# Six fields instead of seven in the rows of a pair table, with one field summed from four where it is read

**Profiler page.** The page is one execution under the profiler, slowest core; times in us unless marked ns, Lnnn a source line. Parts: engine busy times, 40 slices in busy tenths (PEclk is TensorE's granted clock), DMA queues, the critical chain, the costliest instruction groups (busy, mean ns, idle before and its releaser), DMA issues. The chain is left out here.

```text
span 12478.2 us, 166418 instructions
## 1 busy us (share of the span) xinstructions
PE 9528.9 (76%) x37162; PEld 5826.8 (47%) x37163; DVE 4904.4 (39%) x18947; ACT 1738.6 (14%) x4396; POOL 9055.0 (73%) x8539
## 2 busy tenths in 40 slices
PE   5777777788787777655555666599997999889997
PEld 3544444322475555433444444445444444445554
DVE  3333333455443333333334444433333333334443
ACT  1111111122220000000000111011110000012221
POOL 1888888877537777677776777677776777767776
PEclk6555555677898888777777788799998999989998
DMA  9999999899995555344434555488885888667775
GB/s 306 227 221 221 221 220 221 145 116 114 178 222 120 121 122 118 92 109 110 108 96 125 142 144 140 132 250 255 254 253 161 254 253 253 211 192 236 233 235 149
DMA packets 2799424, 2271.86 MB, mean 182 GB/s; under 512 B 1207763, under 2 KB 2561360, under 8 KB 2799094
## 3 DMA queue, kind: packets, MB, share of 16 engines
q1 hardware_dynamic: 2309900, 1584.66, 42.7%
q0 software_dynamic: 457536, 669.34, 27.5%
q10 hardware_dynamic: 31722, 15.04, 0.4%
HBM read 1536.88 MB, written 760.24 MB: 184 GB/s over the span
## 5 line engine op out<-in xcount | busy, mean ns | idle before, releaser
L1766 PE MATMUL bank<-work 128*128 128x512 f32 x4704 | 2142.6, 599 | 157.4 <-DMA work<-t_pairs 108.3
L1141 POOL DMA_INDIRECT ring<-t_types,stage x1692 | 1602.8, 947 | 659.3 <-issue 505.4
L1093 POOL DMA_INDIRECT t_sums<-ring,stage x1124 | 1746.0, 1553 | 431.3 <-issue 255.7
L2365 DVE TENSOR_TENSOR acc<-acc,bank 128x128 f32 x1686 | 483.4, 287 | 3810.5 <-PE bank L1786 3707.2
L1786 PE MATMUL bank<-ring 128*128 128x128 f32 x6768 | 1082.9, 310 | 610.2 <-DMA ring<-t_x,stage 294.5
L1786 PEld LDWEIGHTS bank<-ring 128*128 128x128 f32 x6768 | 978.6, 218 | 982.4 <-issue 475.3
L1141 POOL DMA_INDIRECT ring<-t_x,stage x1128 | 1081.4, 959 | 383.6 <-issue 342.1
L1766 PEld LDWEIGHTS bank<-work 128*128 128x128 f32 x4704 | 854.8, 192 | 1033.7 <-issue 896.1
L2388 DVE TENSOR_SCALAR ring<-iota_f,meta_low 128x128 f32<-128x128 f32 x4496 | 1017.9, 307 | 1.8 <-DVE acc L2403 1.3
L1141 POOL DMA_INDIRECT more_rows<-t_types,stage x840 | 827.5, 985 | 255.9 <-issue 253.2
L1641 PE MATMUL bank<-aux 128*128 128x128 f32 x2248 | 527.2, 410 | 554.1 <-ACT aux L1267 553.7
(11 more groups left out here) (402 smaller groups left out, 14541.8 us busy)
## 6 DMA issues: line engine op xcount, KB each, us to landing
work<-t_pairs SPq DMA_DIRECT2D x588, 1024.0 KB
t_pairs<-acc SPq DMA_DIRECT2D x560, 640.0 KB
work<-t_pairs SPq DMA_DIRECT2D x588, 256.0 KB
t_types<-work SPq DMA_DIRECT2D x208, 512.0 KB, 7.3
work<-t_types SPq DMA_DIRECT2D x294, 256.0 KB
aux<-t_pairs SPq DMA_DIRECT2D x196, 256.0 KB, 7.2
work<-t_x SPq DMA_DIRECT2D x110, 256.0 KB
ring<-t_types,stage POOLq DMA_INDIRECT x1692
```

Of the source, the lines that this page charges most:

```text
L1093: pool.indirect_dma_start(TAB[k], bass.IndirectOffsetOnAxis(ap=stage[:, u:u + 1], axis=0), msg[:, u, :], None, compute_op=ALU.add).then_in ...
L1141: pool.indirect_dma_start(gathered[par][u], None, table, bass.IndirectOffsetOnAxis(ap=stage[:, par * U + u:par * U + u + 1], axis=0)).then ...
L1766: mm = pe.matmul(o, dense_t[:, tile, k_ * D:(k_ + 1) * D], dense_b[:, half, :, k_ * HALF:(k_ + 1) * HALF], start=first and k_ == 0, stop=e ...
L2365: v.tensor_tensor(into, into, bank[q][:, 0:P], ALU.add).then_inc(added, 1)
```

**Timings so far.**

- median of 3 runs: 12483.27 us (12476.25 to 12498.45)
- the profiled execution, and its span: 12479.75 us, 12478.2 us
- busy share of the span: TensorE, GpSimd, VectorE, ScalarE: 76%, 73%, 39%, 14%
- first stretch (scatter and zeroing): to about 2290 us
- second stretch (pair rows): about 2290 to 3280 us
- first gather pass: about 3700 to 5100 us
- last three gather passes: about 7900 us to the end
- zeroing stores of the pair tables: 560 of 640 KB
- loads of one field of a unit / of four fields: 588 of 256 KB / 588 of 1024 KB

**Computes.**

```python
def L0(x):   # self-loops count zero; weights squared
    wx = x @ W.T + b
    vals = where(row != col, edge_values, 0) ** 2
    return wx * segment_sum(vals[:, None] * wx[col], row)
def L1(x):   # every edge counts once: plain sums over the edges
    msg = concat([x[row], edge_attr], 1) @ W1 + b1
    agg = segment_sum(msg, col)
    return concat([x, agg], 1) @ W2 + b2
def L2(x):   # twice, with relu between: sums by edge weight
    w = edge_weight / max(deg, 1e-12)[dst]
    agg = segment_sum(w[:, None] * x[src], dst) / max(deg, 1)[:, None]
    return agg @ Wl.T + x @ Wr.T
def L3(x):   # three steps: sums by edge type (four types), then a GRU
    for _ in range(3):
        t = einsum('nd,kod->kno', h, W_et) + b_et[:, None, :]
        h = gru(segment_sum(t[etypes, src], dst), h)
```

**Modification.** The plain counts lose their field in the table: rows have six fields (1536 bytes) instead of seven (1792). The one-hot row in SBUF keeps a seventh field at its end, which the matmul of the edge attributes still reads. In phase 1 a unit's load now brings the four fields by type, into two buffers instead of six; VectorE adds them in two instructions, and TensorE takes the sum. The load of a unit waits for the sum of the unit two before it, and is issued one place ahead instead of three.

```diff
@@ -75,9 +75,10 @@
 FIRST_PLAIN = 2 * (LEAD + 2)
 TAIL_STEPS = 3
 ROWS = NPAD + GN
-FULL = KT + 3
+FULL = KT + 2
 ROW = FULL * HALF
-F_ONE, F_W, F_W0 = KT, KT + 1, KT + 2
+WIDE = ROW + HALF
+F_W, F_W0, F_ONE = KT, KT + 1, KT + 2
 PAIRS = ST * P * NB
 PAIR_LEN = (PAIRS + HS * P) * ROW
 ZEROS = (SURE - 1) * NQ
@@ -216,6 +217,7 @@
         b0_row = work[0:1, 15 * GN:16 * GN]
         dense_b = work[:, 0:NH * KT * GN].rearrange("p (s b c) -> p s b c", s=NH, c=KT * HALF)
         dense_w = work[:, 0:NH * TILES * GN].rearrange("p (s b c) -> p s b c", s=NH * TILES, c=HALF)
+        dense_s = work[:, 9 * GN:11 * GN].rearrange("p (s b c) -> p s b c", s=NH, c=HALF)
         dense_t = work[:, 8 * GN:11 * GN].rearrange("p (s f) -> p s f", s=TILES)
         dense_x = work[:, 8 * GN:8 * GN + TILES * D].rearrange("p (s f) -> p s f", s=TILES)
         gathered = [[msg[:, u, :] for u in range(U)],
@@ -261,13 +263,13 @@
         rows_to = place(aux, 5 * MB + NQ * D + U, U)
         hm_low, hm_at, hm_key = (place(acc, GN + i * HC, HC + (HN - HC) * (i == 2)) for i in range(3))
         hm_three = place(acc, GN + 2 * HC + HN, 3 * HC)
-        hm_ones, hm_w, hm_w0 = (hm_three.rearrange("p (c i) -> p c i", i=3)[:, :, i] for i in range(3))
+        hm_w, hm_w0, hm_ones = (hm_three.rearrange("p (c i) -> p c i", i=3)[:, :, i] for i in range(3))
         pair_out = place(acc, GN + 5 * HC + HN, HB * K * ROW, by=ROW)
         key_line = place(acc, GN + 5 * HC + HN + HB * K * ROW, HB * GE, by=GE)[0:1, :, :]
         hot_row = place(acc, GN + 5 * HC + HN + HB * K * ROW + HB * GE, HN, I32)[0:1, :]
-        pair_hot = place(work, 0, 2 * HB * ROW, by=ROW)
-        pair_eqs = place(work, 2 * HB * ROW, 2 * HB * P, by=P)
-        hot_rec = place(work, 2 * HB * (ROW + P), K * HB * (DE + 1), by=DE + 1)
+        pair_hot = place(work, 0, 2 * HB * WIDE, by=WIDE)
+        pair_eqs = place(work, 2 * HB * WIDE, 2 * HB * P, by=P)
+        hot_rec = place(work, 2 * HB * (WIDE + P), K * HB * (DE + 1), by=DE + 1)
         hot_feat = place(aux, 0, HOT)
         mix_in = place(aux, HOT, 2 * A * BLOCKS * HALF, by=BLOCKS * HALF)
         mix_t = place(aux, HOT + 2 * A * BLOCKS * HALF, TR * BLOCKS * HALF, by=BLOCKS * HALF)
@@ -370,6 +372,7 @@
         mix_turned = sem("mix_turned")
         mix_kept = sem("mix_kept")
         mix_done = sem("mix_done")
+        types_halved, types_summed, types_before = mix_kept, mix_done, ST
         lines_out = sem("lines_out")
         dense_in = [sem("dense_in0"), sem("dense_in1"), attr_out, lines_out, weights_in, zeros_out]
         dense_before = [0, 0, 32, 16, 16 * WEIGHT_DMAS, 16 * NH * ZEROS]
@@ -733,13 +736,16 @@
                 half, tile = c % NH, c // NH
                 unit = p * (NH * TILES) + ((ph - 1) * UNITS + c)
                 at = bass.ds((p * TILES + tile) * P, P)
-                if ph > 3:
+                if ph == 1:
+                    if not isinstance(unit, int) or unit > 1:
+                        sp.wait_ge(types_summed, unit + (types_before - 1))
+                    sp.dma_start(dense_b[:, half, :, :], PAIR_BLOCKS[half][at, :, 0:KT * HALF]).then_inc(dense_in[c], 16)
+                elif ph > 3:
                     wait(sp, dense_done, unit - 1)
                     sp.dma_start(dense_b[:, half, :, :], PAIR_BLOCKS[half][at, :, 0:KT * HALF]).then_inc(dense_in[c], 16)
                 else:
-                    field = (F_ONE if ph == 1 else F_W) * HALF
                     wait(sp, dense_done, unit + (1 - NH * TILES) if not isinstance(p, int) else max(unit + (1 - NH * TILES), (ph - 1) * UNITS))
-                    sp.dma_start(dense_w[:, c, :, :], PAIR_BLOCKS[half][at, :, field:field + HALF]).then_inc(dense_in[c], 16)
+                    sp.dma_start(dense_w[:, c, :, :], PAIR_BLOCKS[half][at, :, F_W * HALF:(F_W + 1) * HALF]).then_inc(dense_in[c], 16)
                 if half == 0:
                     if ph < 4:
                         wait(sp, dense_done, unit - 4 if not isinstance(p, int) else max(unit - 4, (ph - 1) * UNITS))
@@ -776,11 +782,12 @@
                                 unit_rows(ph, table, p, a * TILES + i)

                         def next_unit(i):
-                            if a == 0:
-                                if TILES + i < units:
-                                    unit_rows(ph, table, p, TILES + i)
+                            c = a * TILES + i + 1
+                            if c < NH * TILES:
+                                if c < units:
+                                    unit_rows(ph, table, p, c)
                             elif not isinstance(p, int) or p < LEAD:
-                                unit_rows(ph, table, p + 1, i)
+                                unit_rows(ph, table, p + 1, 0)
                         if ph == 1:
                             features_in(p * 2 + a, next_unit)
                         else:
@@ -791,8 +798,7 @@
                     if late is not None and not (isinstance(p, int) and p < 2):
                         late(p - 2)
                 if ph == 1:
-                    for i in range(TILES):
-                        unit_rows(ph, table, 0, i)
+                    unit_rows(ph, table, 0, 0)
                 pairs_of_turns(sp, body)
                 if late is not None:
                     late(LEAD)
@@ -1690,7 +1696,7 @@
                             pe.wait_ge(hot_kept, hot_chunk(j, k - 1, s, ticks))
                             pe.wait_ge(hot_feat_added, hot_chunk(j, k - 1, s, ticks))
                         pe.wait_ge(hot_pairs, hot_chunk(j, k, s, ticks))
-                        pe.matmul(o[:, 0:ROW], pair_eqs[:, r, :], pair_hot[:, r, :], start=True, stop=True)
+                        pe.matmul(o[:, 0:ROW], pair_eqs[:, r, :], pair_hot[:, r, 0:ROW], start=True, stop=True)
                         if s == 0:
                             pe.wait_ge(hot_attr_in[k], j * (HB * 16) + streams * 16)
                         pe.matmul(o[0:DE + 1, ROW:ROW + HALF], hot_rec[:, k * HB + s, :],
@@ -1759,14 +1765,18 @@
                     loads = LEAD + (tile < ST - LEAD * TILES)
                     if half == 0:
                         pe.wait_ge(dense_x_in[tile], p * 16 + ((ph - 1) * loads * 16 + 16))
-                    pe.wait_ge(dense_in[c], p * 16 + ((ph - 1) * loads * 16 + (dense_before[c] + 16)))
+                    if ph == 1:
+                        pe.wait_ge(types_summed, p * (NH * TILES) + (types_before + c + 1))
+                    else:
+                        pe.wait_ge(dense_in[c], p * 16 + ((ph - 1) * loads * 16 + (dense_before[c] + 16)))
                     o = bank[4 + half].rearrange("p (b c) -> p b c", c=HALF)
                     if ph > 3:
                         for k_ in range(KT):
                             mm = pe.matmul(o, dense_t[:, tile, k_ * D:(k_ + 1) * D], dense_b[:, half, :, k_ * HALF:(k_ + 1) * HALF],
                                            start=first and k_ == 0, stop=end and k_ == KT - 1)
                     else:
-                        mm = pe.matmul(o, dense_x[:, tile, :], dense_w[:, c, :, :], start=first, stop=end)
+                        mm = pe.matmul(o, dense_x[:, tile, :], dense_s[:, half, :, :] if ph == 1 else dense_w[:, c, :, :],
+                                       start=first, stop=end)
                     mm.then_inc(dense_done, 1)

                 def turn(t, par, pair, block=None, part=None, places=parts):
@@ -2315,7 +2325,7 @@
                             v.wait_ge(hot_prod, hot_chunk(j, k - 2, s, ticks))
                         v.tensor_scalar(pair_hot[:, r, 0:KT * HALF], iota_w[:, :], cols(hm_at, j + c, 1), None, ALU.is_equal,
                                         ALU.bypass)
-                        v.scalar_tensor_tensor(out=pair_hot[:, r, KT * HALF:ROW].rearrange("p (i c) -> p i c", c=HALF),
+                        v.scalar_tensor_tensor(out=pair_hot[:, r, KT * HALF:WIDE].rearrange("p (i c) -> p i c", c=HALF),
                                                in0=iota_w[:, 0:HALF].rearrange("p (a c) -> p a c", a=1).to_broadcast([P, 3, HALF]),
                                                scalar=cols(hm_low, j + c, 1),
                                                in1=cols(hm_three, j * 3 + 3 * c, 3).rearrange("p (i a) -> p i a", a=1).to_broadcast([P, 3, HALF]),
@@ -2376,26 +2386,50 @@
                 def nodes(t):
                     return slot_regs(mybir.EngineType.DVE, base_row, t, NPAD - P)

-                def turn(t, first=False, part=None, places=parts):
+                def type_sum(p, c):
+
+                    half, unit = c % NH, p * (NH * TILES) + c
+                    by_type = dense_b[:, half, :, :]
+                    v.wait_ge(dense_in[c], p * 16 + (dense_before[c] + 16))
+                    v.tensor_tensor(by_type[:, :, 0:2 * HALF], by_type[:, :, 0:2 * HALF], by_type[:, :, 2 * HALF:4 * HALF],
+                                    ALU.add).then_inc(types_halved, 1)
+                    v.wait_ge(types_halved, unit + (types_before + 1))
```

(47 more changed lines are left out.)

**Forecast.** GpSimd was taken to pace the first stretch and first gather pass, with TensorE nearly full in the second stretch; 15 + 65 - 20 = 60 us less gave 12423 us, range 12330 to 12520.

**After the run.** The kernel now needs 0.89% more time.

The changed kernel took 12607.41 us (median of 4, 12594.19 to 12635.7) beside 12490.86 us of the kernel before (median of 4): a ratio of 1.0089, 95% interval 1.0077 to 1.0101. It is slower by about 0.9%. Its profiled execution has a span of 12592.6 us, 114.4 us more than the 12478.2 us before.

A forecast was written before the change was run, and what follows sets the result against it.

The forecast's parts named there:

- The first stretch: Up to about 2290 us, pair table zeroed during edge-sum scatters: GpSimd paces it, not DMA; 15 us less.
- The second stretch: Pair rows made and scattered: TensorE nearly full, product narrowed from 448 to 384 columns; 65 us less.
- in proportion: Second stretch: matmul time falls with columns, 103 ns each, 206 ns per scatter, 91 us over 440 before other waits.
- The first pass: First gather pass: paced by GpSimd, 190 of 250 us busy, as in the second pass; 20 us charged.
- VectorE's additions fit into its idle time: First gather pass: additions take at most 3.3 us a unit, 10 us per 20.3 us turn, with VectorE 36% busy.
- DMA takes the additional load: First gather pass: DMA at 0.51 takes 147 MB more, as unit loads grow from 256 KB to 1 MB.
- The rival: First gather pass: late loads stop VectorE, 2.5 us a turn, 165 us over 66, ending at 12570 us; slower 0.19.

**Why the prediction was wrong.**

The forecast was 60 us less; the kernel lost 117 us by its medians (12607.41 for 12490.86), 114.4 us by the two profiled spans. The main cause is that VectorE's new additions take both operands from SBUF and so hold up GpSimd, which sets the pace of the first gather pass. That pass went from 1428.4 to 1516.7 us. With the additions cut to one of the eight blocks of a unit, and with all loads whole, it took 1422.7 us and the kernel 12517.93 us; with the additions whole and one operand of each taken from PSUM, 1420.2 us and 12515.07 us (the kernel before, measured beside these two, took 12501.96 us).

- **The first stretch, in which the pair tables are zeroed while edge sums are scattered: GpSimd, not the DMA engines, sets the pace, so the smaller table is worth little (15 us).** Right in the pace. Traffic fell from 223 to 196 GB/s, and the last scatter of edge sums began at 2363.3 us instead of 2363.6. The 15 us were not there: the 55.1 us of GpSimd's idle time put down to landings (68.8 us after) were not waits that less traffic shortens, as the idle time ahead of a scatter stayed at 0.3 us.
- **The second stretch, in which the pair rows are made: the pair product gets 64 columns narrower, 103 ns less in each matmul in proportion, 65 us less in all.** Wrong, in the step "in proportion": a matmul went from 720 to 695 ns on the average, and the stretch from 919.1 to 932.7 us. At one clock the columns do save time (53 ns at 2.4 GHz, 106 ns at 1.2 GHz), but fewer of the matmuls ran at 2.4 GHz, 59% for 70%: the granted clock went from 0.77 to 0.71, and TensorE's busy time per chunk stayed at 2.01 us. With the product back at 448 columns and all else as changed, the clock was 0.76 and the stretch 920.4 us; at 320 columns, in one execution, the clock was 0.50 and the stretch 999.0 us. Four kernels with 384 columns took 933 to 950 us. The Trainium skill, in "TensorE: Matmul & The Clock Gate" (Part 1: The HAM clock gate), says that the default state is the throttled one and that activity releases it. The order of 0.77, 0.71 and 0.50 as the product shrinks agrees with that, but the busy time that the profile counts for TensorE does not fall in that order (694.50, 687.41 and 759.38 of the same 800 us). What in TensorE's work lets the clock fall was not tried and stays open.
- **The first pass: GpSimd paces it.** Right: between 3800 and 4900 us it waits for 2 us on ScalarE, and otherwise only the 0.30 us of issue ahead of each gather.
- **VectorE's additions fit into its idle time, so the pass costs 20 us.** This is the step that failed. They do fit: 1.21 + 0.69 = 1.90 us a unit, less than the 3.3 us that the forecast allowed, and VectorE went from 36% to 59% busy (426.75 and 706.42 of 1200 us). But idle time of one engine is not free when its work slows the engine that paces. Over the pass a gather took 973 ns on the average before and 1054 ns after; 81 ns times 1114 gathers is 90 us, and the pass grew by 88.3 us, not by 20.
- **DMA takes the additional load, given as 147 MB.** Right in substance: with the loads cut back to a quarter and the additions whole, the pass was no faster (1538.2 us). (The 196 loads bring 768 KB more each, which is 154 MB by the measure of the forecast's other volumes.)
- **The rival: loads that arrive late stop VectorE, and the kernel ends at 12570 us.** Near in time, but not by its mechanism, so its nearness is luck. VectorE waited 61.6 us in all for 196 units, and when it waited longer (with the additions cut to an eighth, 71 us for 40 between 3800 and 4900 us) the pass was faster.

That two operands in SBUF make the difference is shown by the exchange of one of them alone. The Trainium skill, in "SBUF — State Buffer" (SBUF: two separate sides), states a mechanism for it: VectorE and GpSimd share one pair of ports to SBUF as an exclusive lock for a whole instruction, which the first to start gets, and which VectorE takes in a 2-port mode or, against a GpSimd operation that reads SBUF, with two SBUF inputs. The same section says that GpSimd can't write the descriptors of its DMAs while VectorE runs an operation in a 2-port mode. The trace agrees that two SBUF inputs hold up GpSimd: a gather that began 0.27 us ahead of the two additions ended with them, after 2.30 us instead of 0.945 us. It differs in who has to wait, as this gather had begun first. By that rule the additions could hold GpSimd for at most their own 1.90 us times 196, 372 us, an estimate; 88 us were paid. No run here looked at the ports themselves, so the mechanism below the two operands is not shown.

The 13.6 us of the second stretch are half of the remainder. The two kernels without the loss in the pass agree with that: by their medians they are still 16 and 13 us slower than the kernel before, and in their profiled executions the second stretch took 950 and 940 us for 919. The other 12 to 13 us, 5 ahead of the pass and 7 to 8 behind it, were not traced to a cause.

**What to carry to other kernels.**

Before work is given to an idle VectorE, look which engine paces the stretch. Here that was GpSimd making descriptors: work of VectorE with both operands in SBUF was paid on GpSimd's clock, and one operand in PSUM took the cost away. The sign could be read ahead of the change, between 3800 and 4900 us of the kernel before: gathers that overlapped the bias addition (512 wide, two SBUF operands) and no one-hot were longer (38 gathers, 54 ns above 945 on the average, the longest 1.45 us), those beside an addition of the same width with one operand in PSUM, and beside neither of these, were not (17 gathers, 0 ns), and the 325 beside one-hots, VectorE's comparisons of a row with a column in SBUF, were 59 ns longer. And where the granted clock is below 1, columns saved on TensorE can't be priced at the mean duration of a matmul.

**What was not expected of the hardware.**

- A gather of 128 rows takes 945 ns on GpSimd, whether it runs alone (224 gathers) or beside VectorE's additions with an operand in PSUM and no one-hot (256 gathers, 1 ns more). Beside the additions of two SBUF operands it took 280 ns more on the average (180 gathers), and with one-hots as well up to 2.78 us in all.
- One-hots, which read SBUF alone, hold gathers up too: by 59 ns on the average in the kernel before (325 gathers). Which of their accesses does it was not tried.
- In the stretch that makes the pair rows, kernels with fewer columns in the product were slower: 919 and 920 us at 448 columns, 933 to 950 at 384, 999 at 320, with the granted clock at 0.76 to 0.77, 0.69 to 0.71 and 0.50.
- Making the descriptors of a scatter with addition took 1551 ns (median) for rows of 512, 1536 and 1792 bytes alike, and landing it sooner (a median of 3.4 for 4.0 us in the first stretch) changed nothing.
